# Moving the table setup between engines in an S4D convolution with a LoRA feed-forward

### What does this kernel compute?

```python
# _get_kernel
P = dtA[:, :, None] * jnp.arange(length)
Cs = Cc * (jnp.exp(dtA) - 1.0) / A
K = 2.0 * jnp.einsum('hn,hnl->hl', Cs, jnp.exp(P)).real
# _L0_cond_ref, by FFT in the reference
y = causal_convolution(u_m, K) + u_m * D[:, None]
y = y * mask[:, None, :]
# _L0_ffn_ref, per position
y2 = x @ W_base.T + b_base
z = einsum('bth,erh->bter', x, lora_A[active])
logits = (x @ router_W.T + router_b)[..., active]
alpha = softmax(log(domain_prior[active] + EPS) + logits)
return y2 + einsum('bteo,bte->bto', einsum('bter,eor->bteo', z, lora_B[active]) * 2.0, alpha)
# whole: x + _L0_ffn_ref(_L0_cond_ref(x, ...), ...)
```

### What was edited?

- The coarse angles of channels 0 to 7 are made by two POOL instructions (a tensor_tensor and a tensor_scalar) instead of eight ACT activations; those of channels 8 to 31 are shared: ACT makes 8 to 23 (8 to 16 before the first `t_hi`, 17 to 23 after the second), POOL makes 24 to 31.
- DVE evacuates the first K (`k_sb`) ahead of `u_lo` of channel 0, and makes the masks after `w_lo`.
- The two DVE instructions on `lora_b` go from ahead of the first `t_lo` into step 1; TensorE waits for them ahead of the experts of channel 0 instead of ahead of the first dense matmuls.
- `t_lo` of channel 1 goes from POOL to DVE. DVE finishes the late fine angles (`fine_whole`, `fine_rest`) ahead of the first mask, and takes `coarse_whole` and `coarse_rest` in step 0.
- ACT takes the late fine sines in step 0 (before: step 1); in step 2 it takes the exponential and the z rows ahead of the splits of channel 3.
- The late K products become 24 small matmuls into one 128-partition layout instead of 6 wide ones, so DVE evacuates them in one instruction instead of four.

The diff, with the declaration of one semaphore (`late_coarse_ready`) left out:

```diff
@@ -18,7 +18,7 @@
 BATCHES = ((0, 8), (8, H))
-EARLY = 20
+EARLY, MIDDLE = 17, 24
 ET, E, R = 16, 4, 8
@@ -168,7 +168,7 @@
         first_k_ps = ffn_ps[:, 1, 0, 0:2 * FINE].rearrange("p (g b) -> p g b", g=2)
-        k_ps = pick_ps[:, :].rearrange("p (g h b) -> p g h b", g=G, h=GH)
+        late_k_ps = pick_ps[:, 0:(G - 2) * FINE].rearrange("p (g b) -> p g b", b=FINE)
         pick_a_ps = ffn_ps[:, 0, 0, 0:J * (E * R + E)].rearrange("p (j n) -> p j n", j=J)
@@ -354,11 +354,22 @@
             hs = slice(*BATCHES[0])
-            pool.wait_ge(coarse_ready, BATCHES[0][1])
+
+            def coarse_turns(hs, done):
+                count = hs.stop - hs.start
+                P_.tensor_tensor(ang_c[:, hs], turn[:, 1, hs].rearrange("p (h o) -> p h o", o=1).broadcast_to([P, count, COARSE]),
+                                 coarse.rearrange("p (o n) -> p o n", o=1).broadcast_to([P, count, COARSE]),
+                                 ALU.mult).then_inc(pool_step, 1)
+                pool.wait_ge(pool_step, done + 1)
+                return P_.tensor_scalar(ang_c[:, hs], ang_c[:, hs], const[:, C_OFF:C_OFF + 1], 1.0, ALU.add, ALU.mult)
+
+            pool.wait_ge(turn16_ready, 1)
+            coarse_turns(hs, done).then_inc(pool_step, 1)
+            pool.wait_ge(pool_step, done + 2)
             P_.tensor_scalar(sin_c[:, hs], ang_c[:, hs], MAGIC, 1.0, ALU.add, ALU.mult).then_inc(pool_step, 1)
-            pool.wait_ge(pool_step, done + 1)
+            pool.wait_ge(pool_step, done + 3)
             P_.tensor_scalar(sin_c[:, hs], sin_c[:, hs], -MAGIC, 1.0, ALU.add, ALU.mult).then_inc(whole_ready, 1)
-            done += 1
+            done += 3
             pool.wait_ge(inv_a2_ready, 1)
@@ -389,8 +400,8 @@
             done = decays(*BATCHES[1], done)
-            pool.wait_ge(t_lo_ready, 1)
-            split_t(1, 1)
+            coarse_turns(slice(MIDDLE, H), done).then_inc(late_coarse_ready, 1)
+            pool.wait_ge(t_lo_ready, 2)
...
@@ -419,10 +430,13 @@
-            def sines(n):
+            def fine_sines(n):
                 hs = slice(*BATCHES[n])
...
                 A.activation(sin_f[:, :, hs], ang_f[:, :, hs], ACT.Sin, scale=SIN_TURN).then_inc(sin_ready, 1)
+
+            def coarse_sines(n):
+                hs = slice(*BATCHES[n])
                 act.wait_ge(ang_ready, 2 * n + 2)
@@ -431,9 +445,8 @@
-            act.wait_ge(turn16_ready, 1)
-            coarse_angles(*BATCHES[0])
-            sines(0)
+            fine_sines(0)
+            coarse_sines(0)
             for p in range(2):
@@ -444,22 +457,27 @@
             A.activation(lora_b[LORA_K - 2:LORA_K, :], b_raw[LORA_K - 2:LORA_K, :], ACT.Copy).then_inc(lora_b_hi, 1)
+            act.wait_ge(turn16_ready, 1)
             coarse_angles(BATCHES[1][0], EARLY)
...
             split_t(1, 1, 16)
-            coarse_angles(EARLY, BATCHES[1][1])
+            coarse_angles(EARLY, MIDDLE)
...
                 h = s + 1
-                if inner or 2 <= h < H:
+                def split(h):
                     act.wait_ge(conv_done, h - 1)
...
                     split_t(h, q, loads)
+
+                behind = not inner and s == 2
+                if (inner or 2 <= h < H) and not behind:
+                    split(h)
                 h = s - 2
@@ -473,6 +491,9 @@
+                if behind:
+                    split(s + 1)
+
                 def turned(h):
@@ -489,8 +510,10 @@
                     turned(h)
+                if not inner and s == 0:
+                    fine_sines(1)
                 if not inner and s == 1:
-                    sines(1)
+                    coarse_sines(1)
...
@@ -665,12 +688,8 @@
             def late_k_out():
-                first, last = 2, G
                 dve.wait_ge(k_done, 2)
-                for h in range(GH):
-                    rows = slice(h * COARSE, (h + 1) * COARSE)
-                    k = V.tensor_tensor(k_sb[rows, first:last, :], k_ps[rows, first:last, h], d_lag0[rows, first:last, :], ALU.add)
-                k.then_inc(k_ready, 1)
+                V.tensor_tensor(k_sb[:, 2:], late_k_ps, d_lag0[:, 2:], ALU.add).then_inc(k_ready, 1)
...
@@ -680,29 +699,20 @@
             coarse_side(hs).then_inc(table_ready, 1)
-            dve.wait_ge(u_hi_ready, 1)
-            V.tensor_tensor(u_lo[:, 0], u_raw[:, 0], u_hi[:, 0].bitcast(f32), ALU.subtract).then_inc(u_lo_ready, 1)
             dve.wait_ge(d_loaded, 16)
...
             V.tensor_tensor(k_sb[:, 0:2], first_k_ps, d_lag0[:, 0:2], ALU.add).then_inc(k_ready, 1)
+            dve.wait_ge(u_hi_ready, 1)
+            V.tensor_tensor(u_lo[:, 0], u_raw[:, 0], u_hi[:, 0].bitcast(f32), ALU.subtract).then_inc(u_lo_ready, 1)
...
             V.tensor_tensor(logit_bias[:, :], log_prior[:, :], zt_ps[:, E:2 * E], ALU.add).then_inc(bias_ready, 1)
+            for j in range(J):
+                dve.wait_ge(w_hi_ready, j + 1)
+                V.tensor_tensor(w_lo[:, j, 0:L], w_raw[:, j], w_hi[:, j, 0:L].bitcast(f32), ALU.subtract).then_inc(w_ready, 1)
             dve.wait_ge(len_loaded, 16)
...
                 V.tensor_scalar(mask[:, j], len_i[:, :], const[:, C_STEP + j:C_STEP + j + 1], None, ALU.is_gt).then_inc(mask_ready, 1)
-            for j in range(J):
-                dve.wait_ge(w_hi_ready, j + 1)
-                V.tensor_tensor(w_lo[:, j, 0:L], w_raw[:, j], w_hi[:, j, 0:L].bitcast(f32), ALU.subtract).then_inc(w_ready, 1)
-            dve.wait_ge(w_hi_ready, J + 1)
-            V.tensor_tensor(w_lo[:, :, L:], pick_a_ps, w_hi[:, :, L:].bitcast(f32), ALU.subtract).then_inc(w_ready, 1)
-            dve.wait_ge(lora_b_hi, 2)
-            lo_rows = slice(2 * E * R, 3 * E * R)
-            V.scalar_tensor_tensor(lora_b[lo_rows, :], pick_ps[lo_rows, :], SCALING, lora_b[lo_rows, :].bitcast(f32),
-                                   ALU.mult, ALU.subtract).then_inc(lora_b_ready, 1)
-            b_rows = slice(LORA_K - 2, LORA_K)
-            V.scalar_tensor_tensor(lora_b[b_rows, :], lora_b[b_rows, :].bitcast(f32), const[b_rows, C_LAST:C_LAST + 1],
-                                   b_raw[b_rows, :], ALU.mult, ALU.add).then_inc(lora_b_ready, 1)
             dve.wait_ge(first_block_hi, 1)
@@ -710,6 +720,14 @@
             t_f = did(fine_offset(late))
+            dve.wait_ge(w_hi_ready, J + 1)
+            V.tensor_tensor(w_lo[:, :, L:], pick_a_ps, w_hi[:, :, L:].bitcast(f32), ALU.subtract).then_inc(w_ready, 1)
+            dve.wait_ge(t_hi_ready, 2)
+            V.tensor_tensor(t_lo[:, 1], t_raw[:, 1], t_hi[:, 1].bitcast(f32), ALU.subtract).then_inc(t_lo_ready, 1)
+            after(t_f)
+            t_f = did(fine_whole(late))
+            after(t_f)
+            fine_rest(late).then_inc(ang_ready, 1)
...
@@ -750,28 +768,33 @@
                     if not inner and s == 0:
-                        after(t_f)
-                        table_step[0] = did(fine_whole(late))
+                        dve.wait_ge(coarse_ready, MIDDLE - BATCHES[1][0])
+                        dve.wait_ge(late_coarse_ready, 1)
+                        table_step[0] = did(coarse_whole(late))
                     if not inner and s == 1:
-                        after(table_step[0])
-                        coarse_rest(late).then_inc(ang_ready, 1)
+                        dve.wait_ge(lora_b_hi, 2)
+                        lo_rows = slice(2 * E * R, 3 * E * R)
+                        V.scalar_tensor_tensor(lora_b[lo_rows, :], pick_ps[lo_rows, :], SCALING, lora_b[lo_rows, :].bitcast(f32),
+                                               ALU.mult, ALU.subtract).then_inc(lora_b_ready, 1)
                     if not inner and s == 2:
...
                         after(table_step[0])
+                        dve.wait_ge(amp_c_ready, 2)
                         fine_side(late).then_inc(table_ready, 1)
...
                     after(table_step[0])
-                    fine_rest(late).then_inc(ang_ready, 1)
-                    dve.wait_ge(coarse_ready, H)
-                    table_step[0] = did(coarse_whole(late))
+                    coarse_rest(late).then_inc(ang_ready, 1)
+                if not inner and s == 1:
+                    b_rows = slice(LORA_K - 2, LORA_K)
+                    V.scalar_tensor_tensor(lora_b[b_rows, :], lora_b[b_rows, :].bitcast(f32), const[b_rows, C_LAST:C_LAST + 1],
+                                           b_raw[b_rows, :], ALU.mult, ALU.add).then_inc(lora_b_ready, 1)
                 if not inner and s == 2:
...
                     table_step[0] = did(fine_join(late))
-                    dve.wait_ge(amp_c_ready, 2)
                 if not inner and s == 3:
@@ -790,14 +813,11 @@
-            def k_products(n):
-                pe.wait_ge(table_ready, 2 * n + 2)
-                pe.wait_ge(k_ready, n)
-                first, last = (h // GH for h in BATCHES[n])
+            def k_products(to, first, last):
                 for g in range(first, last):
-                    heads = slice(g * GH, (g + 1) * GH)
```

(23 more changed lines are left out.)

### Where does the old version spend its time?

The page is one execution under the profiler, slowest core; times in us unless marked ns, Lnnn a source line. Parts: engine busy times, 40 slices in busy tenths (PEclk is TensorE's granted clock), DMA queues, the critical chain, the costliest instruction groups (busy, mean ns, idle before and its releaser), DMA issues.

```text
span 207.4 us, 4397 instructions
## 1 busy us (share of the span) xinstructions
PE 187.7 (91%) x1310; PEld 177.9 (86%) x1310; DVE 122.1 (59%) x342; ACT 102.3 (49%) x306; POOL 92.7 (45%) x98
## 2 busy tenths in 40 slices
PE   0579599598998999999999999999999999999992
PEld 0377388488998999999999999999999999999991
DVE  4979868488555555555555555555555555555553
ACT  2779674733336444444444444444444444444331
POOL 5458343556425444444444444444444444444000
PEclk9999889999999999999999999999999999999997
DMA  4910643334169666666656656575756565653332
GB/s 119 288 68 14 243 152 106 99 128 139 45 183 327 205 208 200 204 192 213 198 203 178 223 180 213 167 234 171 220 168 224 168 213 177 216 180 105 102 102 103
DMA packets 20948, 35.66 MB, mean 172 GB/s; under 512 B 3482, under 2 KB 4282, under 8 KB 20812
## 3 DMA queue, kind: packets, MB, share of 16 engines
q1 hardware_dynamic: 20940, 35.57, 53.6%
HBM read 27.09 MB, written 8.47 MB: 171 GB/s over the span
## 4 chain that ended last, share of the span: by engine, by line
PE 68%; DVE 12%; ACT 7%; DMA 6%; issue 3%; SPq 1%; POOL 0%; ACTq 0%
PE ffn_ps L864 40%; PE conv_ps L850 23%; DMA t_raw<-kpad 4%; PE ffn_ps L879 3%; ACT ang_c L431 3%; PE zt_ps L874 2%; DVE o_sb L724 1%; DVE amp L663 1%; ACT c_hi L489 1%; DMA kpad<-k_sb 1%; DVE ang_f L571 1%; DMA modes<-modes_in 1%; DVE sin_f L657 1%; DVE conv_ps L750 1%; SPq L269 1%
## 5 line engine op out<-in xcount | busy, mean ns | idle before, releaser
L864 PE MATMUL ffn_ps<-w_hi,c_hi 128*128 128x292 f32 (+1 forms) x256 | 78.4, 306 | 2.0 <-DVE o_sb L724 1.2
L369 POOL TENSOR_TENSOR u_lo<-u_raw,u_hi 128x512 fp32r<-128x512 f32 x31 | 40.1, 1293 | 87.3 <-ACT u_hi L416 85.9
L864 PE MATMUL ffn_ps<-w_hi,c_lo 128*128 128x292 f32 (+1 forms) x256 | 74.0, 289 | 0.0
L864 PE MATMUL ffn_ps<-w_lo,c_hi 128*128 128x292 f32 (+1 forms) x256 | 73.6, 287 | 0.0
L864 PEld LDWEIGHTS ffn_ps<-w_hi,c_hi 128*128 128x128 f32 x256 | 48.1, 188 | 2.9 <-issue 2.7
L864 PEld LDWEIGHTS ffn_ps<-w_lo,c_hi 128*128 128x128 f32 x256 | 48.4, 189 | 0.0
L864 PEld LDWEIGHTS ffn_ps<-w_hi,c_lo 128*128 128x128 f32 x256 | 48.1, 188 | 0.0
L765 DVE TENSOR_TENSOR c_lo<-conv_ps,c_hi 128x512 fp32r<-128x512 f32 x32 | 22.1, 691 | 41.8 <-ACT c_hi L489 41.8
L373 POOL TENSOR_TENSOR t_lo<-t_raw,t_hi 128x512 fp32r<-128x512 f32 x31 | 41.7, 1344 | 4.1 <-DVE t_lo L710 3.6
L480 ACT ACTIVATE z_t<-zt_ps 98x128 fp32r<-98x128 f32 x32 | 8.9, 278 | 42.0 <-PE zt_ps L874 42.0
L850 PE MATMUL conv_ps<-u_hi,t_lo 128*128 128x512 f32 (+1 forms) x124 | 25.0, 324 | 0.0
(11 more groups left out here) (138 smaller groups left out, 191.8 us busy)
## 6 DMA issues: line engine op xcount, KB each, us to landing
u_raw<-u_in SPq DMA_DIRECT2D x32, 256.0 KB, 3.2
x_sb<-x_in SPq DMA_DIRECT2D x32, 256.0 KB, 2.8
out<-o_sb SPq DMA_DIRECT2D x32, 256.0 KB, 2.1
t_raw<-kpad SPq DMA_DIRECT2D x31, 256.0 KB, 3.7
w_raw<-wt_in SPq DMA_DIRECT2D x1, 1024.0 KB, 7.4
lb<-lb_in SPq DMA_DIRECT2D x1, 256.0 KB
la<-la_in SPq DMA_DIRECT2D x1, 256.0 KB
t_raw<-kpad SPq DMA_DIRECT2D x1, 192.0 KB, 3.6
```

Of the source, the lines that this page charges most:

```text
L369: P_.tensor_tensor(u_lo[:, p], u_raw[:, p], u_hi[:, p].bitcast(f32), ALU.subtract).then_inc(u_lo_ready, 1)
L864: mm = nc.tensor.matmul(ffn_ps[:, p, bank, 0:cols.stop - cols.start], cc[:, p, j * P:(j + 1) * P], w[:, j, cols], start=(n == 0 and j == 0 ...
```

### How long did it take before?

| what | before |
|---|---|
| median of 3 runs | 210.27 us (209.77 to 211.03) |
| the profiled execution's own time | 209.22 us |
| its span | 207.4 us |
| mean granted clock of TensorE, share of full | 0.986 |
| TensorE busy | 187.7 us, 91% |
| DVE / ACT / POOL busy | 122.1 / 102.3 / 92.7 us |

### What was predicted before the run?

TensorE bounds the kernel from about 50 us; earlier first operands and less idle time in steps 0 to 3 move the end. 2.2 + 2.3 - 0.4 + 0.3 = 4.4 us gained, giving 205.9 us, range 204.0 to 208.4.

### Faster or slower?

The kernel now needs 2.8% less time.

| what | after |
|---|---|
| median of 4 runs | 204.37 us (204.00 to 205.18); before, in the same comparison, 210.32 us |
| ratio after/before | 0.972, 95% interval 0.9678 to 0.9763 |
| the profiled execution's own time | 204.0 us |
| its span | 202.2 us (before 207.4) |
| mean granted clock of TensorE | 0.994 |

A forecast was written before the change was run, and what follows sets the result against it.

The forecast's parts named there:

- Step 1: Kernel start: first coarse angles take about 1.1 us on POOL, 2.54 us on ACT; K stored about 1.2 us earlier.
- Step 2: First convolution: 1.44 us of lora_b work gone ahead of first t_lo, plus 1.2 us from earlier K, less queueing: 2.2 us.
- its way to a slower kernel: Late fine angles ahead of DVE's first mask delay first c_lo 2 us; later splits starve channel 3's convolution: about 211.5 us.
- Step 3: First transpose of z: sines in step 0 and splits behind the exponential remove almost all the 2.51 us wait: 2.3 us.
- Giving back 0.4 us in steps 2 and 3: Kernel steps 2 and 3: DVE's queue, 8.93 us busy of 10 from 40 to 50, loses about 0.4 us.
- Late K, 0.3 us: Gap between 60 and 70 us: the single evacuation of the late K brings 0.3 us.

### Why was the prediction right, and where its steps were not?

The direction was right and the time within the range. The gain was 5.95 us where 4.4 us were forecast. Three of the four terms of the sum were mis-sized, and the fourth, the wait of 2.51 us, went mostly for another reason than the one given. That the sum came so near is partly luck: a term of 2.2 us that showed as 0.4 us was made up by others that were too small.

**What the gain is made of.** No single part carries it. Putting parts back in the changed kernel cost: ACT's order in steps 1 and 2 0.7 us, with DVE's order of the late angles 1.7 us, lora_b ahead of the first t_lo 0.9 us, these together 2.8 us; the wide late K products 1.2 us; all of these at once 4.3 us. (A single difference is sure to about 0.8 us.) The largest piece, the 2.8 us, is what stands in DVE's and ACT's queues ahead of the first c_lo, which TensorE needs for its first dense matmuls, and ahead of the first exponential. TensorE had stood 2.51 us ahead of the first transpose of z; in the changed kernel it does not wait there. From DVE's first mask to its second it was 5.73 us, now 2.83 us, and the second mask went from 33.03 to 29.99 us. 2.2 us of these 2.9 us are two angle instructions that no longer run beside POOL's splits: the rest of the late fine angles took 2.05 us, now 0.96, and the whole turns of the late coarse angles 1.64 us, now 0.55. Behind that mask ACT's c_hi began 3 us earlier, and the table load of 1.28 us ran from 32.07 us, ahead of the logits' maximum.

**TensorE's clock was in none of the terms.** In the profiled execution of the kernel before it was 0.50 from 24.5 to 27.5 us, where the changed kernel's had 1.00, and DVE stood 1.91 us ahead of its first mask for the convolution that ran at that clock. So what the two profiles show at this place is in part the clock. Between executions of nearly the same mean clock the gain was 5.2 us instead of 5.95.

**Step 1: the coarse angles on POOL bring 1.2 us. It failed.** With them back on ACT alone the kernel took 204.44 instead of 204.37 us (0.6 us more by the spans), and the first K was evacuated at 15.93 instead of 15.66 us. Two things had been left out. DVE's own chain runs beside POOL there: a DVE instruction of 0.22 us took 0.64 us beside POOL's first coarse instruction of 0.75 us, and the reciprocal that POOL waits for next came at 10.88 instead of 9.97 us. POOL had the whole turns ready 1.1 us earlier (10.89 us, before 11.96), but DVE took them up only 0.15 us earlier (11.84, before 11.99). And what follows the first K is DVE's list of splits and masks, not the load of t alone.

**Step 2: 2.2 us at the first convolution. It failed as an amount.** The first product with the low part of t began 1.05 us earlier (23.19, before 24.24) and the convolution of channel 1 1.49 us earlier (25.47, before 26.96), in part for the lower clock named above. The first dense matmuls came only 0.36 us earlier, with a wait of 1.82 us for the first c_lo (before 0.38): t_lo of channel 1 and the late fine angles now stood ahead of the first mask on DVE, which was busy 9.76 us of the 10 from 20 to 30 us. The forecast had that very risk as its way to a slower kernel. It came true in part and did no harm, because the same angle work no longer stood behind the mask: with DVE's order put back beside ACT's, the first dense matmuls began 1.1 us earlier and the kernel took 1.0 us more than with ACT's order alone put back. lora_b was worth 0.9 us of the 1.44 us that its two instructions take.

**Step 3: ACT's order removes the 2.51 us wait, 2.3 us. The wait went, but mostly for another reason.** With both of ACT's reorderings undone the kernel took 205.09 us, 0.7 us more, and there was still no wait ahead of that transpose, in part because TensorE came to it later at a clock of 0.50. The z rows that it needs were ready at 36.50 us there, at 34.81 us in the changed kernel and at 39.53 us before: ACT's order gave 1.7 us of those 4.7 us. The cause that I gave the wait, ACT's queue, was the last link of the chain; the link that moved most was DVE's second mask. I had read the row of the wait and not what held ACT's first instruction of that queue, a c_hi that had sat 3.86 us behind that mask. The splits behind the exponential alone were worth 0.1 us. The gain at this place, from the convolution of channel 2 (0.38 us earlier) to that of channel 3 (3.71 us), was 3.3 us.

**Giving back 0.4 us in steps 2 and 3: not seen.** The lead grew there, from 3.71 to 3.94 us.

**Late K, 0.3 us. Too small.** With the wide products and four evacuations put back the kernel took 205.57 us, 1.2 us more. The products themselves take 0.60 instead of 1.45 us on TensorE, which I had left out, and the 0.8 us saved in evacuation ends the wait for late windows, 0.59 us before (0.78 us with that part put back).

**What stays open.** With ACT's and DVE's orders, lora_b and the wide late K all put back the kernel still took 208.65 us, 1.6 us less than before (1.0 us by the spans). The trace gives about 1 us of that to a tie between DVE and POOL: before, POOL's u_lo began 0.04 us ahead of the rest of the fine angles on DVE, which then took 2.05 us; here DVE was 0.02 us ahead and took 0.95 us. Which of the start's parts turned it (t_lo of channel 1 on DVE, masks after w_lo, K ahead of u_lo, a little head start), or whether TensorE's clock did, was not tried. DVE's order was not put back without ACT's, so their shares of the 1.7 us stay open too.

### What carries over to other kernels?

Before giving a wait to the engine that released it, follow that engine's queue back to its first instruction and see what held that one: here ACT's queue ended the wait, and most of its delay came from DVE's. Where a setup queue runs without a break, count its whole sum up to each thing that another engine needs; taking work from the front moves a wait more often than it removes it, but parts that shorten the way to the same late point added up (2.6 and 2.8 us, 4.0 and 4.3 us). Moving work to POOL beside a busy DVE chain is not free: read what the DVE instructions then take. And before comparing two profiles at one place, compare the granted clock there.

### What did the runs show of the hardware?

An instruction of DVE that starts behind one of POOL, or the other way round, took up to about twice its time here: DVE's subtraction of 128x768 took 2.05 us when POOL's u_lo had begun 0.04 us earlier, and 0.95 us when it began 0.02 us ahead, with POOL's then 2.07 instead of 1.28 us. So a shift of less than 0.1 us decided which queue paid about 1 us; here it moved the second mask by 1.1 us. The Trainium skill, SBUF — State Buffer, "Who interferes with whom", says that a VectorE instruction with two SBUF inputs and a GpSimd instruction that reads SBUF exclude one another, and that whoever issues first keeps the port for the whole instruction. For this subtraction the trace agrees in both orders. The whole turns of the late coarse angles on DVE took 1.64 or 1.65 us in the kernel before and in the three kernels with DVE's old order, beside POOL's splits, and 0.55 us in the other six, with POOL idle.

The table load ahead of the first exponential did not wait for what the exponential waits for: it began at 32.07 us, right behind the sine, while the logits' maximum ended at 33.42 us. It took 1.28 us, and in the kernel before the exponential began at 38.17 us, 0.01 us behind the load's end. The Trainium skill, ScalarE: Activation LUTs, "What ACT_TABLE_LOAD costs", gives about 1283 ns for the load, as the trace has it, and about 1380 ns for a drain with it; these traces show no such time around it (the instruction ahead ended at 36.86 us, the load began at 36.88 us).

TensorE's granted clock differed between executions of nearly the same work at the same place. It was 1.00 from 24.5 to 30.5 us in the changed kernel and 0.50 there with only ACT's order put back. In the changed kernel the matmuls of 128x384 that do not wait took 0.33 to 0.34 us, in the kernel before, at 0.50, 0.52 us.
